# A three-stage layer kernel: VectorE does the second layer norm's last step one slot later, and GpSimd adds the bias to x1 behind it

**Trace summary.** How to read it: one execution, slowest core, us unless ns; L and a number is a source line. 1 busy time by engine, 2 the same in 40 slices (tenths; PEclk the granted TensorE clock), 3 DMA queues, 4 the chain that set the end, 5 groups by cost and what they waited for, 6 DMA issues and landing times.

```text
span 630.3 us, 18405 instructions
## 1 busy us (share of the span) xinstructions
PE 480.9 (76%) x5739; PEld 397.0 (63%) x5770; DVE 469.6 (74%) x1417; ACT 400.5 (64%) x767; POOL 336.7 (53%) x486
## 2 busy tenths in 40 slices
PE   4488788777878787867867766467589999999960
PEld 1277677666766676655756655454358888888840
DVE  3258998999898999985988886665566666666644
ACT  2247777766776676652756654347659888888840
POOL 2213544355345534525688786755041888878842
PEclk9999998999898989985999996877879999999995
DMA  3463443434354357332653611452133444444249
GB/s 100 99 136 80 118 107 94 94 91 115 101 98 96 91 80 126 87 58 62 95 128 93 144 32 27 131 155 84 27 104 53 91 92 85 93 73 90 46 124 277
DMA packets 166703, 61.09 MB, mean 97 GB/s; under 512 B 116547, under 2 KB 163415, under 8 KB 166628
## 3 DMA queue, kind: packets, MB, share of 16 engines
q1 hardware_dynamic: 161968, 51.65, 37.0%
q0 software_dynamic: 4640, 8.48, 4.8%
q10 hardware_dynamic: 20, 0.01, 0.0%
HBM read 28.40 MB, written 23.28 MB: 82 GB/s over the span
## 4 chain that ended last, share of the span: by engine, by line
PE 35%; DVE 24%; issue 18%; POOL 11%; ACT 4%; DMA 3%; SPq 2%; DVEq 1%; POOLq 0%; ACTq 0%
PE bank L1311 9%; PE bank L1324 7%; DVE p_lo L356 4%; DVE O_tok L887 3%; PE bank L1160 3%; POOL listed L537 2%; POOL results L617 2%; DVE st L794 2%; POOL rstd L526 2%; DVE m_bf L902 2%; PE bank L1288 2%; PE bank L1151 2%; PE bank L1250 1%; PE bank L1255 1%; PE bank L1269 1%
## 5 line engine op out<-in xcount | busy, mean ns | idle before, releaser
L680 ACT ACTIVATE p<-bank 128x512 f32<-128x512 f32 x128 | 76.2, 595 | 58.6 <-PE bank L1255 25.8
L991 DVE TENSOR_TENSOR h_lo<-h,h_hi 128x512 f16<-128x512 f32 x112 | 77.4, 693 | 44.2 <-ACT h_hi L745 43.9
L902 DVE TENSOR_REDUCE m_bf<-bank 128x4 bf16<-128x512 f32 x128 | 86.9, 679 | 21.3 <-PE bank L1269 19.9
L1324 PE MATMUL bank<-W_hi,h_hi 128*128 (+1 forms) x448 | 83.3, 222 | 13.6 <-DVE h_lo L991 13.6
L617 POOL DMA_INDIRECT results<-y_sb,row_info x80 | 79.2, 991 | 19.4 <-issue 17.6
L356 POOL TENSOR_TENSOR p_lo<-p,p_hi 128x512 f16<-128x512 f32 x48 | 56.8, 1182 | 56.2 <-ACT p_hi L685 56.0
L537 POOL DMA_INDIRECT listed<-rows_of,row_no x64 | 64.9, 1014 | 40.0 <-DVE row_no L875 24.1
L685 ACT ACTIVATE p_hi<-p 128x512 f16<-128x512 f32 x128 | 80.6, 630 | 5.5
L1324 PE MATMUL bank<-W_lo,h_hi 128*128 (+1 forms) x448 | 82.9, 222 | 0.0
L1324 PE MATMUL bank<-W_hi,h_lo 128*128 (+1 forms) x448 | 82.8, 222 | 0.0
L742 ACT ACTIVATE h<-bank 128x512 f32<-128x512 f32 x112 | 66.8, 597 | 24.9 <-PE bank L1311 19.3
(11 more groups left out here) (198 smaller groups left out, 1361.9 us busy)
## 6 DMA issues: line engine op xcount, KB each, us to landing
k_rows<-k_parts SPq DMA_DIRECT2D x32, 256.0 KB, 2.7
Ks<-k_rows SPq DMA_DIRECT2D x128, 64.0 KB
ctx_in<-in_ctx SPq DMA_DIRECT2D x16, 256.0 KB, 3.3
Qs<-q_rows SPq DMA_DIRECT2D x128, 32.0 KB
w_in<-in_L_ffn_experts_w SPq DMA_DIRECT2D x16, 256.0 KB, 3.5
yt<-results SPq DMA_DIRECT2D x16, 256.0 KB, 5.2
x_all<-in_x SPq DMA_DIRECT2D x16, 128.0 KB, 2.6
q_rows<-q_parts SPq DMA_DIRECT2D x16, 128.0 KB, 2.4
```

Of the source, the lines that this page charges most:

```text
L680: act.activation(p32[:, s % 2, :], T_ps[s % 2][:, :], ACT.Exp, scale=XSCALE).then_inc(exp_done, 1)
L902: dve.tensor_reduce(m_bf[:, slot, :], M_ps[s % 2][:, :].rearrange("p (n k) -> p n k", k=SK), AX.X, ALU.max).then_inc(max_done, 1)
L991: dve.tensor_tensor(h_lo[k % RING][:, :], h32[k % RING][:, :], h_hi[k % RING][:, :], ALU.subtract).then_inc(hlo_done, 1)
L1324: last = pe.matmul(y[:, t * D:t * D + D], hh[k % RING][:, cols], ww[:, w(c)], start=(first and c == 0 and t == 0 and m == 0), stop=(end an ...
```

**Old kernel.**

| | us |
|---|---|
| median of 3 runs (629.41 to 631.2) | 630.18 |
| the profiled execution, its own time | 632.08 |
| its span, first to last instruction | 630.3 |
| busy: PE 480.9, DVE 469.6, ACT 400.5, POOL 336.7 | |

**Task.**

```
x = x + xattn(_layernorm(x), ctx, ctx)   # 16 heads of 8; ends in a layer norm with gamma and beta
x = x + attn(_layernorm(x))              # one causal head of 128 per batch
x = x + ffn(_layernorm(x))               # shared expert + the best two of eight experts
```

**Modification.** The two instructions of `normalise("x1")` move on VectorE from slot 6, where they stood ahead of the residual sum `x_all`, to slot 7 behind that slot's maximum. GpSimd's `x1b` moves from slot 5 (behind `root`) to slot 7 (behind `p_lo` of unit 6), and waits there for `normed["x1"]`, that is for both `x1n` instructions, instead of for `x1_done`. `root("x2")` changes places in the source only; it is in slot 0 as before.

```
--- before.py
+++ after.py
                     if s == 5 and valid(h - 1):
                         root("x1", h - 1)
-                        pool.wait_ge(x1_done, h)
+                    if s == 0 and valid(h - 3):
+                        root("x2", h - 3)
+                    if s == 7 and valid(h - 1):
+
+                        pool.wait_ge(normed["x1"], (h - 1) * 2 + 2)
                         pool.tensor_tensor(x1b[1 - r][:, :, :], x1[1 - r][:, :, :],
                                            bcast[:, 1:2, :].broadcast_to([P, 2, D]), ALU.add).then_inc(x1b_done, 1)
-                    if s == 0 and valid(h - 3):
-                        root("x2", h - 3)
...
-                    if s == 6 and valid(b):
-                        need(dve, mm["x1T"], b)
-                        normalise("x1", b, x1[1 - r], x1n)
...
+                    if s == 7 and valid(b):
+                        need(dve, mm["x1T"], b)
+                        normalise("x1", b, x1[1 - r], x1n)
                     if s == 7 and valid(h + 3):
                         need(dve, mm["xnT"], h + 3)
                         normalise("x", h + 3, x_all[:, two_tiles(h + 3), :], xn)
```

**Predicted.** VectorE (DVE) was taken as the bound, its x1n pair blocked by GpSimd. Passages 0 to 9 gave -3.2, later ones +0.2 - 0.7 + 0.4: -3.3 us from 630.18 to 626.9, range 625.0 to 628.3.

**Effect.** Change in run time: -0.9%.

The changed kernel took 625.11 us (median of 13 runs, 622.19 to 628.89), the kernel before on the same chip 631.44 (median of 13). The ratio is 0.991, interval 0.9888 to 0.9933: 5.7 us less, with 4.2 to 7.1 inside the interval. I had forecast 3.3 less, 626.9 from the median of 630.18 shown then. The sign and the mechanism of the order were right, and the size was too small. The time lies at the lower edge of my range (625.0 to 628.3), the difference beyond it (-1.9 to -5.2). That the time still fell inside is luck: the kernel before took 631.44 here, 1.3 more than in the runs that I started from. The profiled execution of the changed kernel is the slowest of its 13 runs (628.89, span 627.1).

The account below looks back on a forecast made before the run.

Parts of the forecast that it names:

- The blocked pair: x1n in passages 0 to 9 loses 1.27 us per passage to GpSimd; moved, it runs free and x1T comes 0.15 earlier.
- the third rival: Early passages: x1n waits behind slot 7's maximum for PE's product, x1T comes later than before; 634.6 us, chance 0.09.
- the first rival: Passages 0 to 9: both xn wait for GpSimd, a passage gains only 0.15 to 0.2; 628.4 us, chance 0.17.
- The second: Rival: PE's chain or late GpSimd sends hide the gain, leaving x1T's 0.15 in ten passages; 629.3 us, chance 0.14.
- The bound passes to PE: Between x1T and sm, PE's chain becomes the bound, so DVE's saving of 0.85 us yields about 0.4 a passage.
- The sign that I gave: Expected trace evidence: DVE's sm and its maximum in slot 1 wait for PE in most passages, formerly in three.
- Sum of passages 0 to 9: Seven passages gain 0.4 us each and three (0, 6, 9) gain 0.15 each: 3.2 us.
- another kind: Passages 0, 6 and 9, where DVE's maximum already waits for PE, were to gain only x1T's 0.15 us.
- The clock: PE's gap before x1T shrinks from 1.41 to 1.26, judged negligible; one half-clock stretch more or less allowed, 1.2 us.
- Late passages: Passages 10 to 15: 0.2 lost in 10, nothing in 11, 0.7 gained in 12 and 13, 0.4 lost after.
- My 0.7 for passages 12 and 13 and 0.4 for 14 and 15: 0.7 us gained from p_lo coming earlier (bounds 0 and 1.5); 0.4 lost because x1b delays GpSimd's queue.

Follow-up runs that it names:

- with the fillings: Eight unread 512-column matmuls a turn ahead of PE's waits for x1n and normalised attention output: kernel before 625.08 us, changed kernel 619.48 us.
- x1b behind xn: Changed kernel, with GpSimd's x1b also waiting for xn so that neither xn is held up: 624.93 us, ratio 0.9893.
- new to turn 10: Changed kernel with the old order of x1n from turn 11 on, x1b moved throughout: 625.22 us, ratio 0.9903.
- new from turn 11: Changed kernel with the old order of x1n up to turn 10, x1b moved throughout: 631.34 us, ratio 0.9998.
- x1b alone: Changed kernel with x1n put back in slot 6 ahead of x_all, x1b staying in slot 7: 628.15 us, ratio 0.9942.
- x1n alone: Changed kernel with x1b put back in slot 5, x1n staying in slot 7: 649.34 us, ratio 1.0258.

**Why the prediction was right, and where its size was off.**

*The blocked pair.* Right: `x1n` near 340 ns, `xn` at 545 (450 to 700 forecast), x1T's wait 1.25 (1.26 forecast), statistics of `x_all` 1.44 behind `x1n` (1.45). x1T starts 3.76 us behind DVE's statistics of `x1` (129.71), before it was 3.92 (129.12): 0.16 earlier, where I had 0.15. In passages 1 to 9 `x1n` never waits for slot 7's maximum, so the third rival fell there, and since the first `xn` always passes, the first rival fell too. The second, 0.9 us in all, lies outside the measured 4.2 to 7.1. The Trainium skill ("SBUF — State Buffer", section "Who interferes with whom") says that issue order decides who is held up. The trace agrees: the first `xn`, 0.16 ahead of `x1b`, passes; the second, behind it, waits to its end.

*The bound passes to PE.* Right, and shown by the kernel in which `xn` is never held up: DVE's second saving turns into a wait for PE. The sign that I gave was off in part: the wait falls on the maximum of slot 0, not on `sm`, which waits for PE once in ten passages, as before.

*Sum of passages 0 to 9.* I had 7 x 0.4 + 3 x 0.15 = 3.2, of which 3.1 for the nine intervals measured here. At full clock it is 4.1 to 4.6. An undisturbed passage gives 0.49, with the fillings 0.55, instead of 0.42. Passage 0 went as forecast: 0.15 with the fillings (19.35 to 19.20), and DVE waits for PE there before the change even at full clock (0.52 us, filled). But passage 6 is not of another kind, as I had read from DVE's wait for PE there. From 6 to 7 the kernel before took 22.47 us, filled 21.32, and the changed one, filled, 20.67. So it was a stretch at half clock that made DVE wait, and the gain there is as large as elsewhere. Passage 9 can't be told: it runs into turn 11, where one passage differs by several us from profile to profile.

*The clock.* This is the step that failed: "too little to count on". The gap before x1T shrank just as I worked out, 1.41 to 1.25, and the one before another transpose, that of the normalised attention output, from 1.42 to 1.12. That second wait in 69:282 before and in 69:280 after:

```profile
PE bank L1166 <- DVE O_tok L887: 13.7, 10, 1.5
```

```profile
PE bank L1168 <- DVE O_tok L889: 11.7, 10, 1.2
```

The half clock in the window fell from 13.7 to 3.4 us. It is not one lucky profile: the three kernels with the new order in these turns and no filling (the change, x1b behind xn, new to turn 10) have 3.4 each, the two with the old one (the kernel before, new from turn 11) 13.7 and 17.1. I had the price of a stretch about right ("at most 1.7 us" for 3.4 us; measured 1.0 to 1.3), but let it into the range alone, as one stretch of either sign, where it was 2.6 to 3.1 us in one direction. The range was also narrower than its own terms: the late passages' bounds and one stretch add up to -1.2 to -5.5, not -1.9 to -5.2.

*Late passages.* I had -0.1 in all. The late part alone gives 0.9998, that is 0.1 us less than before, with 1.6 either way. In passage 10 the order of events was as charged; whether it cost the 0.2 can't be seen. PE and DVE rows of it:

```profile
291.92 0.42 PE L1271 MATMUL bank<-Ks,Qs 128*128 128x128 f16 x4
...
292.38 0.69 DVE L904 TENSOR_REDUCE m_bf<-bank 128x4 bf16<-128x512 f32 x1 [0.43 <-PE bank L1271]
...
292.99 0.59 DVE L807 TENSOR_SCALAR x1n<-x,mv,rstd 128x128 f32<-128x128 f32 x2
```

The maximum waits for its product, and `x1n` behind it; from the product's end to the end of `x1n` it is 1.24 us, by my sum 1.28. In passage 11 PE's wait for unit 6 did shrink, from 1.79 to 0.42, and that for unit 1 grew, from 0.98 to 1.88. But I missed a collision there. DVE, GpSimd and PE in passage 11 after:

```profile
313.06 0.59 DVE L807 TENSOR_SCALAR x1n<-x,mv,rstd 128x128 f32<-128x128 f32 x2
...
313.57 2.22 DVE L807 TENSOR_SCALAR xn<-x_all,mv,rstd 128x128 f32<-128x128 f32 x2
...
314.50 1.17 POOL L356 TENSOR_TENSOR p_lo<-p,p_hi 128x512 f16<-128x512 f32 x1
...
315.73 0.18 PE L1290 MATMUL bank<-V_hi,p_hi 128*128 128x17 f16 x1 [0.42 <-POOL p_lo L356]
...
324.90 0.18 PE L1290 MATMUL bank<-V_hi,p_hi 128*128 128x17 f16 x1 [1.88 <-POOL p_lo L356]
```

With two sends ahead of `p_lo`, it comes so late that the pair of `xn` takes 2.22 us and ends with `p_lo` (315.79 against 315.67), not with `x1b`. It costs nothing that the totals show. My 0.7 for passages 12 and 13 and 0.4 for 14 and 15 can't be seen singly.

*What stays open.* The profiles show 7.17 us less in passages 0 to 9, the runs 5.7 in all (4.2 to 7.1). The rest of the span varies more than that between profiles of one order: passage 9 to 10 alone took 34.5 to 37.0 us in the old order and 33.0 to 37.5 in the new one. And the gap before x1T does not set the clock by itself: "x1b alone", with 1.0 there, had 6.8 us at half clock, the change, with 1.25, only 3.4. The other gap goes with it: in "x1b alone" it stayed as before (13.7 us in ten passages), in the change it was 11.7. Each is one profile.

**What to carry to other kernels.**

Before an instruction is moved out of one collision, write down what the other engine will be running at the new place; a pair of moves can gain where each half alone gains less or loses. Where the granted clock is below 1 in the loop, work out what the half clock costs and which idle gap of PE the change makes longer or shorter, since it can cost more than its own length. If such a gap can't be closed, try to fill it with matmuls that nobody reads: here eight a turn took 1% off the kernel before.

**What I had not expected of the hardware.**

In "x1n alone" a wait of PE that grew by 0.68 us (1.41 to 2.09) went with passages longer by 1.8 us in the mean. Matmuls of no use, put into that gap and one other, gave 17.29 of those 206.93 us back, 1.9 a passage, with the first gap at 1.12. The loss does not lie in all passages. In each of passages 3 to 8 PE's clock was at half for 6.8 us: passage 5 took 23.75 us, and with the filling 21.19. Passages 1 and 2 had the same gap of 2.09 and no time at half clock: they took 20.91 and 21.37, with the filling 20.85 and 21.30.
